# A four-layer attention and mixture-of-experts kernel: the order of weight copies, token sends and owner tables changed around its expert phases

**Profile.** The page is one execution under the profiler, slowest core; times in us unless marked ns, Lnnn a source line. Parts: engine busy times, 40 slices in busy tenths (PEclk is TensorE's granted clock), DMA queues, the critical chain, the costliest instruction groups (busy, mean ns, idle before and its releaser), DMA issues. The chain is left out here.

```text
span 1729.5 us, 47809 instructions
## 1 busy us (share of the span) xinstructions
PE 1369.2 (79%) x16850; PEld 1146.1 (66%) x16850; DVE 1065.5 (62%) x3171; ACT 766.3 (44%) x2096; POOL 622.2 (36%) x853
## 2 busy tenths in 40 slices
PE   5999388699999999997779934626974999994670
PEld 4877278577777777886479724526973777773560
DVE  5888443266667667676457476654555999984312
ACT  3556044344444444442136434413433888882330
POOL 2456400313233532413500366570006457434006
PEclk9999599899999999998789966657996999996795
DMA  9940111220000100000123263112322211100123
GB/s 338 381 123 17 39 44 45 58 83 16 16 16 16 34 18 19 29 5 8 35 77 103 68 173 87 51 52 67 92 74 53 87 38 49 31 24 27 58 63 96
DMA packets 126071, 117.15 MB, mean 68 GB/s; under 512 B 23824, under 2 KB 114832, under 8 KB 124560
## 3 DMA queue, kind: packets, MB, share of 16 engines
q1 hardware_dynamic: 111104, 87.71, 16.0%
q0 software_dynamic: 12288, 25.19, 5.0%
q10 hardware_dynamic: 2448, 1.19, 0.2%
HBM read 67.61 MB, written 46.42 MB: 66 GB/s over the span
## 5 line engine op out<-in xcount | busy, mean ns | idle before, releaser
L247 POOL DMA_INDIRECT slots<-rows,dest x192 | 188.0, 979 | 81.9 <-issue 53.9
L1775 PEld LDWEIGHTS l1a_t_ps<-l1a_ctx,s_l1a_w_k 128*128 128x128 f32 x1024 | 118.4, 194 | 25.2 <-issue 25.2
L1775 PE MATMUL l1a_t_ps<-l1a_ctx,s_l1a_w_k 128*128 128x128 f32 x1024 | 124.4, 280 | 0.0
L1765 PE MATMUL l1a_vo_ps<-s_l1a_w_v,l1a_ctx 128*64 128x512 f32 x512 | 116.9, 598 | 0.0
L503 POOL DMA_INDIRECT l3a_y_back<-answers,back x64 | 64.2, 1003 | 135.4 <-DMA answers<-y_sb 119.4
L2673 ACT ACTIVATE l3a_probs<-l3a_s_ps,l3a_least 128x128 f32<-128x128 f32 x384 | 102.3, 406 | 1.0 <-DVE l3a_least L2746 1.0
L1874 ACT ACTIVATE l1a_kt<-l1a_t_ps,s_l1a_null_k 128x512 f32<-128x512 f32 x64 | 44.0, 687 | 129.2 <-PE l1a_t_ps L1775 129.2
L237 POOL TENSOR_SCALAR rows<-x_tok,mean_var,rstd 128x128 f32<-128x128 f32 x96 | 83.9, 881 | 5.2
L2565 PEld LDWEIGHTS l3a_t_ps<-ident,l3a_probs 128*128 128x128 f32 x512 | 60.5, 149 | 34.8 <-issue 20.8
L2666 ACT ACTIVATE l3a_pt<-l3a_t_ps 128x512 f32<-128x512 f32 x128 | 71.0, 607 | 27.4 <-PE l3a_t_ps L2565 26.5
L2746 DVE TENSOR_REDUCE l3a_least<-l3a_s_ps 128x8 f32<-128x1024 f32 x64 | 74.7, 1210 | 7.7 <-PE l3a_s_ps L2578 7.5
(11 more groups left out here) (465 smaller groups left out, 3762.5 us busy)
## 6 DMA issues: line engine op xcount, KB each, us to landing
slots<-l0a_zeros SPq DMA_DIRECT2D x8, 2112.0 KB, 12.3
xs<-slots SPq DMA_DIRECT2D x220, 64.0 KB, 1.9
answers<-y_sb SPq DMA_DIRECT2D x52, 256.0 KB, 2.3
l0a_ctx<-in_ctx_t SPq DMA_DIRECT2D x32, 128.0 KB, 7.5
l1a_ctx<-in_ctx_t SPq DMA_DIRECT2D x32, 128.0 KB
l2d_ctx<-in_ctx_tok SPq DMA_DIRECT2D x8, 512.0 KB, 5.6
slots<-rows,dest POOLq DMA_INDIRECT x192, 2.2
l3a_v_all<-in_l3a_ctx_v SPq DMA_DIRECT2D x64, 36.0 KB
```

What stands on the lines that cost most here:

```text
L247: core.nc.gpsimd.indirect_dma_start(core.slots[:, :], bass.IndirectOffsetOnAxis(ap=core.dest[:, k, i:i + 1], axis=0), self.rows[:, b % ROW ...
L1765: mm = mmul(vo_ps[h * S:(h + 1) * S, b, :, :], ctx_sb[:, i % SLOTS, half, b * S:(b + 1) * S], io["w_v"][:, half, h * 512:(h + 1) * 512], s ...
L1775: mm = mmul(bank_of("keys", i, half)[:, c * P:(c + 1) * P], io["w_k"][:, part, col:col + P], ctx_sb[:, i % SLOTS, part, :], start=(part == ...
```

**Old kernel.**

- median of 3 runs: 1738.12 us (1732.95 to 1739.13)
- profiled execution: 1731.33 us, span 1729.5 us
- TensorE busy: 1369.2 us, 79% of the span; mean granted clock 0.888
- VectorE, ScalarE, GpSimd busy: 62%, 44%, 36%
- layer 0 experts, 203 to 318 us: TensorE busy 90.46 us, clock 0.94
- layer 1 experts, 830 to 1013 us: TensorE busy 160.28 us, clock 0.94
- layer 3 experts, 1595 to 1684 us: TensorE busy 58.84 us, clock 0.87
- scatters after the last rows: layer 0: 14, from 183.80 us; layer 1: 28, from 834.34 us; layer 3: 14, from 1578.34 us
- from one scatter's start to the next: 1.26 us
- one group of the shared expert: 7.85 us (TensorE's runs of matmuls start at 983.27 and 991.12 us)
- TensorE's last matmul of layer 1 ends: 1006.98 us

**Computes.**

```python
# layer 0 experts (layer 3: relu, hidden 256, result times the largest probability)
top1 = jnp.argmax(probs, axis=-1)
for e in range(E):
    h = jax.nn.gelu(jnp.einsum('btc,ch->bth', x, w1[e]) + b1[e], approximate=False)
    y = jnp.einsum('bth,hc->btc', h, w2[e]) + b2[e]
    out = out + jnp.where((top1 == e)[..., None], y, 0.0)

# layer 1 experts
top_logits, idx = jax.lax.top_k(router, K)                      # K = 2
h = jax.nn.silu(jnp.einsum('tc,ech->eth', xf, W1)) * jnp.einsum('tc,ech->eth', xf, W2)
y = jnp.einsum('eth,ehc,te->tc', h, W3, w)
hs = jax.nn.silu(xf @ Ws1) * (xf @ Ws2)                         # the shared expert
y = y + (hs @ Ws3).reshape(b, t, c)
```

**Change tried.** In the ungated expert phases, VectorE copies the weights of tile i+3 ahead of the next group's turned tokens. All three attention phases with their own sends also send tiles in the last two steps (two tiles a step; layer 1: one). Layer 1 sends up to tile 24 at the end of its attention phase and the last 8 tiles in the experts phase; its owners are found in the experts phase, behind the first shared group, and the first weights are copied behind the shared groups, of which three come first and not four.

```diff
--- before.py
+++ after.py
@@ -204,7 +204,7 @@
         self.scattered = list(core.scattered_before)
         for b in range(self.batches):
             core.scattered_before[b % ROW_BUFS] += m * cfg.top * 16
-        self.waiting = []
+        self.waiting, self.sent = [], 0
 
     def tokens_t(self, b):
         if self.cfg.shared:
@@ -364,6 +364,7 @@
     def owners(self, dve):
 
         core, cfg, V, link = self.core, self.cfg, self.core.nc.vector, self.step
+        link.eng = dve
         tiles = cfg.tiles
         link(V.tensor_tensor(self.shift[:, :], core.counts[:, :], self.io["regions"], ALU.add))
         link(V.tensor_scalar(self.rounded[:, :], core.counts[:, :], (P - 1) / 2, ROUND, ALU.add, ALU.add))
@@ -433,10 +434,13 @@
         for i in range(self.FIRST_LATE, self.LAST_WINDOW):
             self.window_pe(pe, i)
 
-    def after_dve(self, dve):
+    def late_batches_dve(self, dve):
         for i in range(self.FIRST_LATE, self.LAST_WINDOW):
             self.window_dve(dve, i)
             self.behind_window_dve(dve, i)
+
+    def after_dve(self, dve):
+        self.late_batches_dve(dve)
         self.owners(dve)
 
     def scatter_ready(self, j, most):
@@ -449,8 +453,9 @@
 
     def step_pool(self, pool, j, updated, most):
 
-        for i in self.scatter_ready(j, most if j < TILES - 2 else 0):
+        for i in self.scatter_ready(j, most):
             self.scatter(pool, i)
+            self.sent = i + 1
         if j % 2 == 0 and j >= 2:
             pool.wait_ge(updated[0], updated[1] + j)
             self.rstd_out(pool, (j - 2) // 2)
@@ -461,11 +466,11 @@
         self.rstd_out(pool, self.batches - 1)
         self.rows_out(pool, self.batches - 1)
 
-    def send_rest(self, pool):
-
-        for n in range(TILES, TILES + 10):
-            for i in self.scatter_ready(n, TILES):
-                self.scatter(pool, i)
+    def send_up_to(self, pool, end):
+
+        for i in range(self.sent, end):
+            self.scatter(pool, i)
+        self.sent = end
 
     def ends_phase(self, on_pool=True):
         steps = self.step.value - self.at["route_step"]
@@ -858,13 +863,15 @@
             for s, v in loaded:
                 dve.wait_ge(s, v)
             link = Link(dve, done["route_step"], at["route_step"])
-            for r in range(HIDDEN):
-                weights(r)
             for g in range(front):
                 for c in range(units):
                     gate_unit(g, c)
                     if c == 1 and g > 0:
                         add_shared(g - 1)
+                if g == 0 and behind is not None:
+                    behind.owners(dve)
+            for r in range(HIDDEN):
+                weights(r)
             if front:
                 add_shared(front - 1)
             for r in range(tiles):
@@ -890,7 +897,7 @@
         @block.gpsimd
         def _(pool):
             if behind is not None:
-                behind.send_rest(pool)
+                behind.send_up_to(pool, TILES)
             if not here:
                 return
             pool.wait_ge(done["ways_back"], at["ways_back"] + 1)
@@ -926,6 +933,8 @@
                 sp.dma_start(core.answers[s * GN:s * GN + n, :].rearrange("(t p) d -> p t d", p=P),
                              y_sb[:, s % 2, 0:n].rearrange("p (t d) -> p t d", d=D)).then_inc(core.y_stored[s % 2], 16)
 
+    if behind is not None:
+        behind.ends_phase()
     for b in range(2):
         core.stored_before[b] += len(range(b, groups, 2))
     for s in range(groups):
@@ -1143,10 +1152,10 @@
                 shares(link)
             ways_back(link)
             for i in range(tiles):
+                if i + PLAIN_HIDDEN - 1 < tiles:
+                    weights(i + PLAIN_HIDDEN - 1)
                 if i % GT == 0 and i // GT + 1 < groups:
                     xs_out(i // GT + 1)
-                if i + PLAIN_HIDDEN - 1 < tiles:
-                    weights(i + PLAIN_HIDDEN - 1)
                 if plugs and 8 <= i < 8 + Plugs.PIECES:
                     plugs.piece(dve, i - 8)
             if out is not None:
@@ -1534,7 +1543,7 @@
                 if tile(j - 1):
                     dispatch.step_pool(pool, j - 1, updated, 2)
             dispatch.last_rows(pool, updated)
-            dispatch.send_rest(pool)
+            dispatch.send_up_to(pool, TILES)
 
         @block.vector
         def _(dve):
@@ -1929,8 +1938,9 @@
                 if tile(j + AHEAD1 + Y_BUFS):
                     arrivals.gather(pool, j + AHEAD1 + Y_BUFS)
                 if tile(j - 1):
-                    dispatch.step_pool(pool, j - 1, updated, 2)
+                    dispatch.step_pool(pool, j - 1, updated, 2 if j < TILES - 1 else 1)
             dispatch.last_rows(pool, updated)
+            dispatch.send_up_to(pool, TILES - 8)
 
         @block.vector
         def _(dve):
@@ -2026,9 +2036,8 @@
                 if tile(j + 1):
                     sums(j + 1)
                     scale_p(j + 1)
-            dispatch.after_dve(dve)
-
-    dispatch.ends_phase()
+            dispatch.late_batches_dve(dve)
+
     arrivals.ends_phase()
     one, two = TILES, 2 * TILES
     core.attention_signals.phase_ends({
@@ -2820,7 +2829,7 @@
 
 
 L0_FFN = Experts("l0f", 512, ACT.Gelu, top=1, b1=True, b2=True, br=True)
-L1_FFN = Experts("l1f", 176, ACT.Silu, top=2, gated=True, shared=352, front=4, gathered_here=3)
+L1_FFN = Experts("l1f", 176, ACT.Silu, top=2, gated=True, shared=352, front=3, gathered_here=3)
 L2_FFN = Experts("l2f", 256, ACT.Silu, top=2, gated=True, br=True)
 L3_FFN = Experts("l3f", 256, ACT.Relu, top=1, b1=True, b2=True, br=True, times_prob=True)
 EVERY_FFN = (L0_FFN, L1_FFN, L2_FFN, L3_FFN)
```

**After the run.** The kernel now needs 2.5% less time.

The kernel with the change takes 1692.07 us (median of 4 runs, 1689.74 to 1699.88) where the kernel before, timed beside it, takes 1736.33 us: a ratio of 0.9754, with a 95% interval of 0.9714 to 0.9793. The medians lie 44 us apart, 36 to 50 us by the interval. The profiled execution is the slowest of the four, 1699.88 us.

The account below looks back on a forecast made before the run. TensorE was taken to bound the ungated expert phases, and scatters the path between attention and experts. Gains of 20 + 9 + 12.5 = 41.5 us gave 1696.6 us, set to 1698 for new waits, range 1688 to 1713.

Parts of the forecast that it names:

- new waits: Ungated expert phases: the new copy order opens some waits anew; a little of the gain put back, from 1696.6 to 1698 us.
- The weight copy first: Ungated expert phases, layers 0 and 3: TensorE no longer waits at group starts for weights behind tokens; 10.5 + 9.5 = 20 us gained.
- The sends in the last steps: Between attention and experts: four of 14 scatters move into GpSimd's idle time; 4 us gained in layer 0, 5 in layer 3.
- Layer 1: forecast 12.5 us: Layer 1: earlier phase start 4 us and shorter way to turned slots 12.5 gained, moved shared group costs 4; 12.5 us net.
- the term by which the phase begins as soon as the sends are out: Layer 1's experts: begin when sends up to tile 24 are out, about 829.5 us, not behind owners at 833.3; 4 us gained.
- From the phase's beginning to the first turned slots: Layer 1's experts: 16 scatters hide behind three shared groups, so this stretch takes 31 us, not 44; 12.5 us gained.
- The moved shared group: Layer 1's end: one shared group, 7.85 us, moves there, with gathered updates now mostly beneath it; a cost of 4 us.
- The forecast's rival: Whole kernel: busier TensorE granted 0.87, not 0.888, adds about 28 us; with half the gains lost, 1745 us; no own chance.

**Why the prediction was right, and where one term was wrong.**

The forecast was 1698 us with a range of 1688 to 1713, from a sum of 41.5 us gained, of which 1.4 were put back for new waits; 1692.07 us was measured, 44 us off. The cause of the outcome is idle time of TensorE taken out at three places, each of which was also run alone: the weight copy ahead of the tokens (1713.67 us, 24 us off), layer 1's new order (1727.26 us, 10 us off), and the sends in the last steps of layers 0 and 3 (1725.36 us, 12 us off). The three add to 46 us, as much as the whole within its interval of 36 to 50 us.

- **The weight copy first: forecast 20 us, right.** It was said that TensorE waits at each group's start for a weight copy that stands behind the token copy, and that nothing takes the place of this wait. The waits fell from 14.9 us in layer 0 and 11.9 us in layer 3 to 5.7 and 1.8 us, by 19 us; over all traces the stretch from the first turned slots to the last summing matmul went from 108 to 96 us in layer 0 and from 78 to 68 us in layer 3, by 21 us. No new wait came in its place. What is left of the wait in layer 0 belongs to other work on VectorE, as was said. This is the largest part.
- **The sends in the last steps: forecast 4 us in layer 0 and 5 us in layer 3, right.** The first turned slots came 32.8 to 33.4 us behind the last scores of layer 0's attention and not 37.7, and 40.3 to 41.1 us in layer 3 (43.5 in the first trace, whose clock was lower there) and not 45.4. Ten scatters and not 14 are left behind the last rows, at 1.26 us each. The forecast read the 7.6 us from layer 0's last scatter to the first turned slots as one piece; 6.6 of them pass before the new phase begins, and they did not change.
- **Layer 1: forecast 12.5 us, measured 10: the term by which the phase begins as soon as the sends are out, 4 us earlier, was wrong.** In relation to the last matmul of the attention scores the phase began 2.6 us later, not 4 us earlier. The last scatter ended at 816.9 us and VectorE's last instruction at 816.4, and the next phase began only at 823.75. The sends themselves were out when forecast: 38.6 us behind the scores, which is 829.4 us in the trace before, where 829.5 was said. With no scatters at the end of that phase it began 0.3 us behind VectorE's last instruction; with four it began 6.6 us behind the last scatter. An attention phase of layer 1 that GpSimd leaves right behind a scatter thus ends 6.6 to 6.9 us later than the scatter instruction does. The forecast took the instruction's end for the end. In the kernel before, this cost didn't show in layer 1, because the last scatter of that phase had ended at 796.6 us, 37 us before VectorE was done with the owners. But it could be read there in layers 0 and 3, whose attention ends on scatters: 6.6 us (201.3 to 207.9 us) and 8.2 us (1595.85 to 1604.03 us).
- **From the phase's beginning to the first turned slots: forecast 31 us, measured 30.2, so 13.6 gained where 12.5 were counted.** The 16 scatters hide behind the three shared groups, and with VectorE's work on the owners among the shared groups TensorE has one wait of 1.5 us more there.
- **The moved shared group: forecast a cost of 4 us, measured 3.7** (from the last turned slots to layer 2, 50.2 us and not 46.5): the update of `x` now runs beneath TensorE's work, and 1.1 us and not 5.3 are left behind TensorE's last matmul.
- **Left out of the forecast: 2.6 us gained in layer 1's tiles** (from the first turned slots to the last, 88.8 to 86.2 us; 88.5 to 89.1 us in the five traces in which TensorE had idled just ahead, 85.8 to 86.8 us in the three in which it had not). Before, TensorE had idled 7.6 us ahead of them and did its first four transposes in 1.12 us and its first 18 projections in 4.21 us; without the idle time the same work took 0.60 and 2.27 us. The granted clock was 0.50, its lower level of 1.2 GHz, over the first 6 us of the tiles before, and 1.00, its upper level of 2.4 GHz, over the first 6 us after. The Trainium skill (TensorE: Matmul & The Clock Gate, section "What's actually happening") puts it this way: "the default state is throttled, and activity releases the throttle". The traces agree: with the sends at the phase's end left out TensorE idled 9.4 us ahead of the tiles, the same 18 projections took 4.21 us again, and the kernel took 1696.82 us, though its phase had begun 7 us earlier in relation to the scores. With half as many sends there, 3.1 us of idle time were followed by the same 4.21 us.

That layer 1 still came within 2.5 us of its forecast is luck in part: the border cost 6.6 us more than was counted, and 2.6 us of clock and 1.4 us in the two terms above made up for some of it. In the whole the shortfall doesn't show either, since the weight copy alone gave 24 us where 20 were counted and the sends alone 12 where 9 were.

The forecast's rival, that a TensorE without pauses would be granted a lower clock, did not come: the mean was 0.888 in the profiled executions before and after, and 0.894 or 0.895 in the other three of the kernel after.

The first trace shows 31 us gained and not 44. That execution was the slowest of its four, 10 us above the fastest; layer 0's attention took 4.4 us and layer 3's 2.4 us longer in it than in the trace before. In layer 3 the granted clock was lower shortly before the last scores (0.91 over 20 us, where a kernel with the same sends and the old length had 1.00). In layer 0 the cause is not settled; the added sends there come behind the stretch that was longer. A single run of the same kernel later took 1696.37 us beside one of 1732.47 us for the kernel before, 36 us less.

**What to carry to other kernels.**

Where an engine feeds a faster one from one queue, put first the copy whose inputs are long ready, and behind it the one whose input has only just been asked for: here a swap of four lines gave half of the gain. Move work into a border between phases only after looking at what ends the phase: behind a scatter of GpSimd it was not the instruction's end but 6.6 to 8.2 us more, and two other borders of the same kernel had shown it beforehand. Idle time taken out just ahead of a dense stretch pays a second time, by the clock: 2.6 us here.

**What the runs showed of the hardware.**

- A scatter of 128 rows of 512 bytes costs GpSimd 0.96 us, and the next one starts 1.26 us behind its start, in runs of 4 to 28 of them alike. In the kernel after, layer 0's first loads were issued 2.35 us behind the last scatter's end (199.92 + 0.96, and 203.23 us); the page of the profile gives 2.2 us from a scatter's issue to its landing.
- The Trainium skill (DMA: Bandwidth & Descriptors, section "Anatomy of one DMA — SWDGE (gpsimd) path") gives about 2.0 us plus the bytes at 436 GB/s for a DMA issued from GpSimd, so an estimate of 2.15 us for these 64 KB. The 2.2 us of the profile's page agree.
- Leaving a phase right behind such a scatter took, in layer 1, 6.6 us with four scatters at its end (one trace) and 6.9 us with eight (three traces); in layer 0 it took 6.6 us and in layer 3 8.2 us, in all eight traces, with ten scatters or with 14. With the last scatter long past, the next phase began 0.3 us behind VectorE's last instruction. It isn't the wait for the data alone: the loads of the slots, which wait for it, were issued 2.35 us behind the scatter in layer 0. What the rest of the time is spent on, and why it is longer in layer 3, was not shown.
- Waits of TensorE of 3.1, 7.6 and 9.4 us ahead of layer 1's tiles were each followed by a granted clock of 0.50 in the first 6 us of the tiles, read as one stretch; without a wait it was 1.00 there.
